# Eight-core layer norm, masked matmul and routed LoRA matmul: the last four feature tiles of two token chunks computed token-major in eight blocks

### Which function is being tuned?

```python
x = layernorm(x + (x @ masked(weight).T + bias))          # layer 1, 4096 -> 4096
logits = x @ Wr.T                                          # 8 experts, top 2 weights w
lora = einsum('ter,te,eor->to', x @ A.T, w, Bm) * 2.0      # rank 16 for each expert
x = layernorm(x + (x @ Wb.T + bias + lora))                # layer 2, 4096 -> 4096
```

### What does the change do?

Chunks 2 and 3 run in units up to feature tile 27 (28 tiles in pairs of units). The last four tiles, 512 features, are computed in eight blocks of 128 tokens: 32 matmuls with 128 tokens of X as the stationary operand and the weights of all four tiles (four pieces of 128 columns, from the four slots) streaming, four matmuls with an identity that add the residual, and one for the low-rank part. The result is token-major already. VectorE adds the bias, sums a row, and works out the moments of this block alone, with the sums of the other 28 tiles made by matmuls once in block 0. The other seven groups of a block are turned between the matmuls of the next block (those of the last block behind it), and each block is scaled, shifted and stored by itself. The tile with a place of its own is now tile 27; the results go to a ring of 12 buffers.

```diff
-    u += [(2, n, tc) for n in range(KT - LGRP) for tc in (2, 3)]
-    u += [(2, n, tc) for tc in (2, 3, 3) for n in range(KT - LGRP, KT)]
+    u += [(2, n, tc) for n in range(KT - DIR) for tc in (2, 3)]
...
+BLOCKS = 8
+GROUPS = 8 * BLOCKS
+TURNS = 7
+TURN_KT = (3, 5, 7, 9, 11, 13, 25)
...
+        wall = sbuf("wt", [128, NW * WT * 128], BF16)
+        wt = [wall[:, i * WT * 128:(i + 1) * WT * 128] for i in range(NW)]
+        wtok = wall[:, :].rearrange("p (i c) -> p i c", c=WT * 128)
...
-            for g in range(GIN, GIN + 3):
-                turn(g)
-            part_sums(2)
-            for g in range(GIN + 3, GROUPS):
-                turn(g)
+            for j in range(3 * KT - DIR, 3 * KT):
+                t.wait_ge(s_w[slot_of(j)], 16 * loads_of(j))
+            for b in range(BLOCKS):
+                tc, o = 2 + b // 4, (b % 4) * 128
+
+                t.wait_ge(s_evict, NUNITS - NB + 1 + b if b < 2
+                          else NUNITS + b - 1)
+                for kt in range(KT):
+                    t.matmul(acc(b)[:, :], xt(tc, kt)[:, o:o + 128],
+                             wtok[:, :, kt * 128:(kt + 1) * 128],
+                             start=(kt == 0), stop=False)
+                    if b == 0 and kt == 16:
+                        token_sums()
+                    if b and kt in TURN_KT:
+                        turn(8 * (b - 1) + TURN_KT.index(kt))
+
+                for j in range(DIR):
+                    t.matmul(acc(b)[:, j * 128:(j + 1) * 128],
+                             xt(tc, KT - DIR + j)[:, o:o + 128], ident[:, :],
+                             start=False, stop=False)
+                t.matmul(acc(b)[:, :], g_t[:, tc * TW + o:tc * TW + o + 128],
+                         wtok[:, :, KT * 128:WT * 128],
+                         start=False, stop=True).then_inc(s_unit, 1)
+            for q_ in range(TURNS):
+                turn(8 * (BLOCKS - 1) + q_)
...
+            def block_evict(b):
+
+                no = NUNITS + 1 + b
+                v.wait_ge(s_unit, no)
+                if b == 0:
+                    v.wait_ge(s_bl, 16)
+                v.tensor_tensor(yb[b % 2], acc(b)[:, :], biasl, ALU.add
+                                ).then_inc(s_evict, 1)
+                v.wait_ge(s_evict, no)
+                step(v.reduce_sum(rs[:, b:b + 1], yb[b % 2], axis=AX))
...
+            for b in range(BLOCKS):
+                block_evict(b)
+                block_moments(b)
+                for q_ in range(1, 8, 2):
+                    finish(8 * b + q_)
```

More of the change, by code:

```diff
@@ L36 @@
 GRP = 4
-LGRP = 5
+DIR = 4
 def make_units():
@@ L79, with loads_of @@
 NUNITS = len(UNITS)
[L80 to L108, removed]
+BLOCKS = 8
+GROUPS = 8 * BLOCKS
+TURNS = 7
+TURN_KT = (3, 5, 7, 9, 11, 13, 25)
 def tile_no(ph, n):
     return ph * KT + n
-LAST_TILE = 3 * KT - 1
+EXTRA = 3 * KT - DIR - 1
+AFTER = {3 * KT - 1: EXTRA - NW}
 def slot_of(i):
-    return NW if i == LAST_TILE else i % NW
+    return NW if i == EXTRA else i % NW
+def loads_of(i):
+    return 1 if i == EXTRA else i // NW + 1 - (i == 3 * KT - 1)
 LAST_OF_TILE = {}
@@ L139, in build_program @@
     bf_ = dram_in("bf", [128, KT])
+    bl = dram_in("bl", [128, DIR * 128])
     wr = dram_in("wr", [128, KT * E])
@@ L143, in build_program @@
                          kind="ExternalOutput").ap()
-    outt = nc.dram_tensor("outt", [8, 128, D], F32, kind="ExternalOutput").ap()
+    outt = nc.dram_tensor("outt", [BLOCKS, 128, D], F32, kind="ExternalOutput").ap()
     rdr = nc.dram_tensor("rdr", [NTC, KT, 128, TW], BF16, kind="Internal").ap()
@@ L164, in build_program @@
         X = sbuf("X", [128, NTC * KT * TW], BF16)
-        wt = [sbuf(f"wt{i}", [128, WT * 128], BF16) for i in range(NW)]
+        wall = sbuf("wt", [128, NW * WT * 128], BF16)
+        wt = [wall[:, i * WT * 128:(i + 1) * WT * 128] for i in range(NW)]
+        wtok = wall[:, :].rearrange("p (i c) -> p i c", c=WT * 128)
         ovA = sbuf("ovA", [128, 4096], BF16)
@@ L174, in build_program @@
         wnx = ovB[:, 2560:3072]
-        lora5 = ovB[:, 3072:3200]
+        lorax = ovB[:, 3072:3200]
         stg = [sbuf(f"stg{i}", [128, TW], BF16) for i in range(NST)]
@@ L205, in build_program @@
         nmt = sbuf("nmt", [128, 8], F32)
+        ex = sbuf("ex", [128, 8], F32)
+        rs = sbuf("rs", [128, 8], F32)
+        rq = sbuf("rq", [128, 8], F32)
+        tsum = sbuf("tsum", [128, 16], F32)
+        biasl = tmp[:, 0:TW]
+        yb = [tmp[:, TW:2 * TW], lgT[:, :]]
         pm = [psum(f"pm{i}") for i in range(NB)]
@@ L230, in wblk @@
         def wblk(i, kt):
-            if i == LAST_TILE:
-                return lora5 if kt == KT else ovA[:, kt * 128:(kt + 1) * 128]
+            if i == EXTRA:
+                return lorax if kt == KT else ovA[:, kt * 128:(kt + 1) * 128]
             return wt[i % NW][:, kt * 128:(kt + 1) * 128]
+        NOT_ = 12
+        sums4 = [S[:, j * TW:(j + 1) * TW] for S in (S1, S2) for j in (0, 1)]
         def fstage(g):
-            tc, k = (2, 2, 0, 3)[g // 16], g % 16
-            o = (tc * KT + 2 * k) * TW
-            return X[:, o:o + 2 * TW].bitcast(F32)
+            r = g % NOT_
+            if r < 4:
+                o = ((r // 2) * KT + KT - DIR + 2 * (r % 2)) * TW
+                return X[:, o:o + 2 * TW].bitcast(F32)
+            if r < 8:
+                return ostg[r - 4]
+            return sums4[r - 8]
         def xpiece(tc, p):
@@ L286, in build_program, with turn_no, acc @@
         s_nmt = sem("s_nmt")
-        s_ot = [sem(f"s_ot{i}") for i in range(16)]
+        s_ot = [sem(f"s_ot{i}") for i in range(NOT_)]
+        s_bl = sem("s_bl")
+        s_bq = sem("s_bq")
+        s_ts = sem("s_ts")
         s_v = sem("s_v")
         block = st.enter_context(nc.Block())
-        tside = [ph_, pstA, pstB]
-        tall = tside + [pm[1], pm[2], pm[3], pm[0]]
+        tring = [ph_, pstA, pstB, pm[2], pm[3], plog]
+        def turn_no(g):
+            return TURNS * (g // 8) + g % 8
         def tbank(g):
-            return tside[g % 3] if g < GIN else tall[(g - GIN) % 7]
+            if turn_no(g) == TURNS * BLOCKS - 1:
+                return pm[0]
+            return tring[turn_no(g) % 6]
+        def acc(b):
+            return pm[b % 2]
         @block.gpsimd
@@ L319, in load_w @@
                                 ).then_inc(s_w[NW], 16)
-                    g.dma_start(lora5, wb[n, :, KT * 128:WT * 128]
+                    g.dma_start(lorax, wb[n, :, KT * 128:WT * 128]
                                 ).then_inc(s_w[NW], 16)
@@ L323, in load_w @@
                 if i >= NW:
-                    g.wait_ge(s_unit, LAST_OF_TILE[i - NW])
+                    g.wait_ge(s_unit, LAST_OF_TILE[AFTER.get(i, i - NW)])
                 if ph == 0:
@@ L375, in _ @@
                 sums(no)
-            for i in range(done, 2 * KT):
+            for i in range(done, 2 * KT - DIR):
                 load_w(1 + i // KT, i % KT)
+            g.wait_ge(s_x1, NTC * 16)
+            g.dma_start(biasl, bl).then_inc(s_bl, 16)
+            for n in (KT - 1, KT - 4, KT - 3, KT - 2):
+                load_w(2, n)
         @block.sync
@@ L442, in _ @@
                 sy.dma_start(outt[b, :, q_ * TW:(q_ + 1) * TW], fstage(g)
-                             ).then_inc(s_ot[g % 16], 16)
-            for s in s_ot:
-                sy.wait_ge(s, 16 * GROUPS // 16)
+                             ).then_inc(s_ot[g % NOT_], 16)
+            for r in range(NOT_):
+                sy.wait_ge(s_ot[r], 16 * len(range(r, GROUPS, NOT_)))
         @block.tensor
@@ L510, in lora, with token_sums @@
                 ph, n, tc = UNITS[i]
[L511 to L514, removed]
+                t.matmul(pm[i % NB][:, :], wblk(tile_no(ph, n), KT),
+                         g_t[:, tc * TW:(tc + 1) * TW],
                          start=False, stop=True).then_inc(s_unit, 1)
[L517 to L523, removed]
+            def token_sums():
+                t.wait_ge(s_s1, NUNITS)
+                t.wait_ge(s_s2, NUNITS)
+                for b in range(BLOCKS):
                     o = 2 * TW + b * 128
@@ L533, in turn @@
                 b, q_ = g // 8, g % 8
-                last = g - 3
                 if g == 0:
                     t.wait_ge(s_fin, 64)
[L537 to L549, removed]
+                    t.wait_ge(s_evict, NUNITS)
+                if tbank(g) is plog and b == 0:
+                    t.wait_ge(s_ts, 1)
+                if tbank(g) is pm[0]:
+                    t.wait_ge(s_evict, NUNITS + BLOCKS - 1)
+                elif turn_no(g) >= 6:
+                    k = turn_no(g) - 6
+                    last = 8 * (k // TURNS) + k % TURNS
                     t.wait_ge((s_fa, s_fv)[last % 2], last // 2 + 1)
@@ L594, in _ @@
                     t.wait_ge(s_w[slot_of(j)],
-                              32 if j == LAST_TILE else 16 * (j // NW + 1))
+                              (32 if j == EXTRA else 16) * loads_of(j))
                 t.wait_ge(s_evict, bank_user(i))
```

(78 more changed lines are left out.)

### Where does the old version spend its time?

How to read it: one execution, slowest core, us unless ns; L and a number is a source line. 1 busy time by engine, 2 the same in 40 slices (tenths; PEclk the granted TensorE clock), 3 DMA queues, 4 the chain that set the end, 5 groups by cost and what they waited for, 6 DMA issues and landing times.

```text
span 1963.5 us, 25888 instructions; the slowest of 8 cores (1955.9 to 1963.5 us)
## 1 busy us (share of the span) xinstructions
PE 1875.3 (96%) x9101; PEld 875.4 (45%) x9101; DVE 1005.3 (51%) x1345; ACT 205.7 (10%) x332; POOL 146.5 (7%) x235
## 2 busy tenths in 40 slices
PE   0698999999999999999999999999999999999996
PEld 0243444444444444444444444444444444444466
DVE  3224555545555455666754876233334666643345
ACT  0001000000000000001101010000001010000023
POOL 1300000000000000003312000000000000000000
PEclk9799999999999999999999999999999999999998
DMA  9999888888888888898847545353446888863438
GB/s 154 174 188 175 130 119 107 111 120 123 112 104 115 124 122 107 125 164 198 168 137 135 105 83 99 72 102 70 99 91 125 194 179 174 184 120 70 87 106 260
DMA packets 125696, 256.73 MB, mean 131 GB/s; under 512 B 18688, under 2 KB 84480, under 8 KB 113152
## 3 DMA queue, kind: packets, MB, share of 16 engines
q0 software_dynamic: 28080, 154.22, 49.0%
q1 hardware_dynamic: 69840, 75.68, 20.2%
q10 hardware_dynamic: 27648, 25.18, 4.1%
HBM read 333.71 MB, written 58.72 MB: 200 GB/s over the span
## 4 chain that ended last, share of the span: by engine, by line
PE 91%; DMA 5%; DVE 2%; issue 1%; another core or an unknown queue 1%; SPq 0%; ACT 0%; POOL 0%; DVEq 0%; POOLq 0%; ACTq 0%
PE pm L600 82%; PE pm L572 3%; DMA ovA<-mask 3%; DMA wt<-w 2%; PE ph L477 1%; PE pm L512 1%; DVE bs L648 1%; DMA ovB<-X 1%; PE plog L483 0%; PE pstB L572 0%; PE pstA L572 0%; PE ph L572 0%; PE plog L572 0%; PE pstA L461 0%
## 5 line engine op out<-in xcount | busy, mean ns | idle before, releaser
L600 PE MATMUL pm<-X,wt 128*128 128x512 bf16 (+1 forms) x7744 | 1675.7, 376 | 7.7 <-DVE wt L663 7.7
L600 PEld LDWEIGHTS pm<-X,wt 128*128 128x128 bf16 x7744 | 756.0, 98 | 896.2 <-issue 16.4
L688 DVE SCALAR_TENSOR_TENSOR stg<-pm,bat,ovB 128x512 bf16<-128x512 f32 x120 | 90.1, 751 | 332.4 <-PE pm L600 266.9
L954 ACT ACTIVATE sq<-stg 128x512 f32<-128x512 bf16 x192 | 120.9, 630 | 1254.6 <-DVE stg L688 877.8
L710 DVE TENSOR_TENSOR S<-S,sq 128x512 f32<-128x512 f32 (+1 forms) x235 | 160.0, 681 | 23.6 <-issue 3.1
L648 DVE TENSOR_REDUCE bs<-ovA 128x2 f32<-128x2048 bf16 x64 | 143.8, 2279 | 31.7 <-DMA ovA<-mask 31.7
L692 DVE SCALAR_TENSOR_TENSOR X<-pm,bft,X 128x512 bf16<-128x512 f32 (+1 forms) x69 | 49.1, 711 | 179.5 <-PE pm L512 178.8
L692 DVE SCALAR_TENSOR_TENSOR stg<-pm,bft,X 128x512 bf16<-128x512 f32 x64 | 47.9, 750 | 172.9 <-PE pm L512 165.3
L703 DVE TENSOR_TENSOR S<-S,stg 128x512 f32<-128x512 f32 x168 | 116.3, 692 | 29.8 <-DVE stg L688 19.4
L572 PE MATMUL pm<-X,wt 128*128 128x512 bf16 x256 | 61.3, 404 | 63.7 <-DMA X<-xk 34.1
L329 POOL DMA_DIRECT2D wt<-wb x63 | 33.8, 536 | 794.1 <-PE pm L512 764.5
(11 more groups left out here) (95 smaller groups left out, 440.8 us busy)
## 6 DMA issues: line engine op xcount, KB each, us to landing
wt<-wb POOLq DMA_DIRECT2D x63, 1056.0 KB, 10.1
ovA<-mask POOLq DMA_DIRECT2D x64, 512.0 KB, 8.6
wt<-w POOLq DMA_DIRECT2D x32, 1024.0 KB, 15.6
X<-xk POOLq DMA_DIRECT2D x32, 512.0 KB, 53.7
ovB<-X SPq DMA_DIRECT2D x512, 32.0 KB, 7.6
rdr<-stg ACTq DMA_DIRECT2D x128, 128.0 KB, 8.8
X<-rdr SPq DMA_DIRECT2D x32, 512.0 KB, 10.3
out<-ovA SPq DMA_DIRECT2D x64, 256.0 KB, 6.2
```

The source lines that it names most:

```text
L600: mm = t.matmul(bank[:, 0:sp.stop - sp.start], wblk(tile_no(ph, n), kt), xt(tc, kt)[:, sp], start=(kt == 0), stop=(ph == 0 and kt == KT - 1))
L688: v.scalar_tensor_tensor(dst, bank, bat[:, n:n + 1], xres[i % NXR], ALU.add, ALU.add).then_inc(s_evict, 1)
L954: sc.activation(sq[i % NSQ][:, 0:sp.stop - sp.start], src, AF.Square).then_inc(s_sq, 1)
```

### How fast was the old version?

| | |
|---|---|
| measured time, median of 3 | 1965.05 us |
| time of the profiled execution | 1965.07 us |
| its span on the slowest core (core 5) | 1963.5 us |
| spans of the 8 cores | 1955.9 to 1963.5 us |
| TensorE busy | 1875.3 us (96% of the span) |
| VectorE busy | 1005.3 us (51%) |
| ScalarE busy | 205.7 us (10%) |
| chain that ended last: TensorE, DMA, VectorE | 91%, 5%, 2% |

### What was expected?

TensorE was taken to bound the kernel up to the last stretch; its end at 1942.5 us plus 4.7 us moments and 8.7 us stores gave a 1956 us span, the time 1.6 us above: 1957.5 us, between 1952 and 1964.

### Faster or slower?

The edit hardly moved the run time (-0.33%).

The changed kernel took 1960.12 us (median of 7 runs), the kernel before 1966.03 us beside it: a ratio of 0.9967, with a 95% interval of 0.9954 to 0.9980, about 6.5 us faster. The profiled execution took 1960.73 us, with a span of 1959.2 us on its slowest core, again core 5, and spans of 1949.3 to 1959.2 us over the cores. One execution of each kernel took over 2190 us, in the changed kernel's case with one die at a lower clock; the ratios leave such executions out.

A forecast was written before the change was run, and what follows sets the result against it.

The forecast's parts named there:

- its 13.4 us: Tail behind TensorE's last matmul: 13.4 us instead of 21 us, with 8 groups left to store instead of 16.
- the moments at 4.7 us: Tail, first part: moments of one block, an eviction, a row sum and the short chain take 4.7 us, before 4.8.
- scaling and storing at 8.7 us: Tail, second part: 8 groups, 2.1 MB, need 8.7 us behind the moments.
- some 15 us for the same step before: Tail of the kernel before: 4.19 MB went out in some 15 us.
- 2 us of it do not shrink with the bytes: Storing in the tail: 2 us of some 15 us taken as fixed.
- cost what the old ones did: Matmuls of the last four tiles: eight blocks stream as many columns as the eight units they replace, 57.0 us.
- the last block would end at 1942.5 us: End of TensorE's work: its last block ends near 1942.5 us, as before the change.
- the sums of eight blocks in block 0: TensorE's token sums for all eight blocks, done once in block 0: some 3.5 us.
- the prediction's 73 us: TensorE's eight blocks together, with streaming, residual additions, turned groups and sums: 73 us.
- 236 GB/s: Stores while blocks stream: a block offers 2.1 MB in 8.9 us, 236 GB/s, so the ring should not fill.
- Its way to a slower kernel: Stores from 1885.6 us: at 211 GB/s 16.8 MB need 79.5 us, time 1967 us; chance of slower by over 0.2%: 0.09.

### Why was the prediction right, and where it was off?

**The main cause.** The change is faster because half as many bytes are left to store when TensorE has done its last block: 2.1 MB (8 groups of 128 tokens by 512 features) instead of 4.2 MB (16 groups). On core 5 the time from the last matmul to the end of the span fell from 21.0 us (1942.45 to 1963.5 us) to 13.2 us (1946.02 to 1959.2 us). Before, the DMA engines carried the tail's bytes from 1949 to 1962 us, 13 us at 322 GB/s; after, from 1951.7 to 1957.9 us, some 6 us, with 347 GB/s in the middle. That is 7 us less; the chain of moments adds the rest, 4.1 us to the first scaling instead of 5.0 us. With the stores of the second last block held back, so that 4.2 MB stood there again in an otherwise unchanged kernel, the tail was 19.6 us and the kernel took 1.0001 times as long as before: the whole gain was gone. The prediction named this cause: 21 us before, 13.4 us after, for a time of 1957.5 us; 1960.1 us was measured, inside its range. That its 13.4 us came so near to 13.2 us is in part luck, as two errors cancel. It put the moments at 4.7 us, and they took 3.9. It put scaling and storing at 8.7 us, and they took 9.3: it counted some 15 us for the same step before, where 1947.3 to 1963.5 us are 16.2 us, and assumed that 2 us of it do not shrink with the bytes, where 3.1 us did not (1.8 us from the moments to the first byte, 1.3 us from the last byte to the end).

**TensorE's work.** The prediction held that the matmuls with 128 tokens as the stationary operand and four pieces of weights streaming cost what the old ones did. They do: they start 0.216 us apart, and a unit of 33 old ones took 7.12 us, 0.216 us each. Blocks 1 to 7 are 8.9 us apart as summed. That the last block would end at 1942.5 us, as the last matmul before, was the step that failed: on core 5 it ended at 1946.02 us. The term mis-sized is the sums of eight blocks in block 0, put at 3.5 us and so at 10.8 us for the block. Block 0 took 14.2 us, because its 16 matmuls of sums, narrow and in float32, ran in one piece from 1872.97 to 1876.9 us, and TensorE's granted clock fell from 2.4 to 1.2 GHz before they ended (1.00 until 1875.5 us, 0.50 from 1876 us): the next 15 matmuls took 6.29 us where they take 3.4 us at full clock. The clock fell on six of the eight cores, to a mean of 0.83 or 0.91 over 20 us. With the same sums handed out two at a time between the streamed matmuls the clock stayed at full on all eight cores, and block 0 took 9.8 us up to its residual instead of 13.7 us. In the kernel before, the largest such run had four blocks' sums and took 1.7 us on core 5, and the clock was 1.00 on all eight cores from 1885 to 1920 us; the prediction priced the 16 from it by the matmul, and left the clock out. The start-to-start times at the two clocks are those that the Trainium skill gives ("TensorE: Matmul & The Clock Gate", Part 1, under "Wait — 56ns, not 53.3ns?"): 215.7 and 426.7 ns for 512 columns; the trace agrees with 0.216 and 0.427 us.

**What the clock cost in the time.** From the start of block 0 to the last matmul of the last block TensorE took 73.4 us on the two cores whose clock did not fall, 75.0 us on the three with a mean clock of 0.91 and 76.7 us on the three with 0.83, core 5 among them. So the fall cost 1.7 or 3.4 us, and without it the prediction's 73 us hold. In the profiled executions core 5 thus won 7.8 us in the tail, lost 3.6 us before it, and its span is 4.3 us shorter; over all the executions that the ratio counts the gain is some 6.5 us. The kernel before had a loss of this kind too: between 1916 and 1926 us TensorE stood still for 2.05 us on every core, waiting for ScalarE to empty a PSUM bank, and behind that the clock fell on three cores (1, 2 and 3; on core 1 it was 0.50 from 1924 to 1926 us), which took 1.7 us longer than the others from there to their last matmul. The changed kernel has no such stop. With the sums spread out TensorE took 72.8 us for the eight blocks on all eight cores, so in the trace that is the cure; but the kernel with them stood at 0.9960 of the kernel before against 0.9967, with intervals that overlap, so what it gives in the time is open.

**The stores in the stream.** The prediction let 236 GB/s flow without filling the ring of 12. The trace shows 237 GB/s at 0.69 to 0.74 of the DMA engines' time, and TensorE busy for all of 1900 to 1945 us. Its way to a slower kernel, stores at 211 GB/s, did not come about: 211 GB/s was a mean over a window of 20 us in which the DMA engines stood still for the first 4 us, waiting for the moments and the first scaling, and again behind the last byte; in between they moved 322 GB/s. The Trainium skill puts the limit of HBM for one core near 358 GB/s ("DMA: Bandwidth & Descriptors", Specifications); by it, 2.1 MB would take an estimated 5.9 us and 4.2 MB 11.7 us. The trace is near it, with some 6 us and 13 us; single microseconds went above it, up to 406 GB/s from 1960 to 1961 us in the kernel before.

**How far this goes.** Cutting the stores of the last block to an eighth shortened the tail only from 13.2 to 10.4 us. The first 2.1 MB taken from the tail were worth some 7 us (6.4 us when they were put back), the next 1.8 MB only 2.8 us, where 347 GB/s would give an estimated 5.3 us: what is left is moments, scaling, and the issue and landing of the last stores, one after another.

### What carries over to other kernels?

When the last results all leave in one burst, read the DMA share and the GB/s of the window behind the last matmul. Where the share is near 1, as here, the bytes that stand there help to set the end, and blocks that finish and store one by one are worth about (bytes less) / (rate while busy), here 2.1 MB at 322 GB/s, an estimated 6.5 us, until the chain behind the last block takes over. Take that rate from a window in which the DMA share stays near 1, not from a mean with a gap in it. And price a run of very narrow matmuls by what follows it too: here 16 of them in one run cost up to 3.4 us more through the clock than their own time, and none of that when handed out between wide ones. Look at the granted clock on every core before calling TensorE busy.

### What did the runs show of the hardware that was not expected?

TensorE was recorded as busy without a gap and still lost its clock. In the three kernels that have the 16 sums in one run (the changed one, the one with stores held back, and the one with the last stores cut) the clock between 1866 and 1890 us fell on 6, 7 and 7 of the 8 cores; in the two kernels without that run (sums spread out, or one block's sums alone) on none of 16. The fall came while the sums still ran or right behind them (on core 5 of the changed kernel the clock was 0.50 from 1876.0 to 1882.5 us, and the sums ended at 1876.9 us), and the clock stayed low while the engine was at work on 512-column matmuls. Whether the one column or the float32 of the sums matters was not tested.
